# Causal attention inside a fused layer: value products of two key blocks together, and row maxima in other pieces

## The chip, the cores and the metric

The kernel runs on one core of a Trainium2 chip, as one program in one launch. The metric is device time in microseconds (us), the median of several executions.

## What is computed

A layer of three parts on x, 2 sequences of 2048 tokens with 256 features, in float32:

```
x = x + 0.5 * experts(layernorm(x), wg, W, b)        # 8 experts, top 1
x = x + attention(layernorm(x), Wq, Wkv, Wo)         # 16 heads of 16 features, causal
x = x + 0.5 * experts(layernorm(x), wg, W, b)
```

The attention is what the change touches:

```
sim = einsum('bhid,bhjd->bhij', q * dh ** -0.5, k)   # masked above the diagonal
m   = max(sim, axis=-1)
e   = exp(sim - m)
out = einsum('bhij,bhjd->bhid', e, v) / (sum(e) + 1e-8)
```

The maximum of each row is really computed. Scores would be too coarse with q and k rounded to bf16 once, so each is held as three bf16 parts, six products of parts are stacked along the contraction (96 rows), and three rows more carry the negated row maximum, in three bf16 parts too. One bf16 matmul with 99 rows then gives sim - m.

## The kernel before, in words

The stages follow one another: constants, experts (`moe`), projection (`project`), attention (`attend`), output product (`output`), experts. Only `project` and `attend` are touched.

**Groups.** Attention works in 8 groups of 4 heads of one sequence. Q and K of a group are in one of two sets of buffers, so that the next group's are there while one is computed. Group 0 is written out, groups 1 to 6 are three turns of a loop of two groups, group 7 is written out and has no next group.

**Units.** `UNITS` lists the 40 units of a group: window w of 512 queries (0 to 3) with key block kb of 128 keys, kb from 0 to 4w+3. The last four units of a window lie on the diagonal, and only 512, 384, 256 and 128 of the queries count there. The windows begin at units 0, 4, 12 and 24. A unit has two halves of two heads. For each half TensorE makes the transposed scores (L1144), two matmuls of up to 512 columns into a PSUM pair `score[half]`, and ScalarE makes the exponential (L950) of both at once into `ex`, a ring of four units. TensorE may write `score[half]` again when the exponential of that half of the unit before is done. On the diagonal GpSimd sets the masked triangle of `ex` to zero (L923). The product with the values (`pv`, L1109) is four float32 matmuls of 32 output rows, one for each head, each at its own quarter of the array; in the trace each shows as two, so a unit has eight. The 32 rows are 16 features and 16 copies of the sum of the exponentials. At a window's end ScalarE copies the sums (L937), TensorE turns them (L1092), and VectorE divides (L1014 to L1019).

**Jobs.** The row maxima have to be known before a group's scores with maxima are made. They come from another set of scores, query rows by keys (`chunk_scores`, L516), made from the same Q and K without the three rows. `CHUNKS` lists 160 chunks for a group: query tile t of 128 queries, one head, up to 512 keys. VectorE takes the maximum of a full chunk by a reduction (L526); a chunk on the diagonal, 128 to 512 wide, needs a mask added, by one instruction with an accumulator (L527). These go through `bank`, a ring of three PSUM banks: a job may be written when the job three before it has been read. Also jobs in that ring are the transposes of finished maxima (`rows`, L1083) and the turned windows.

**Order.** The order is made when the program is built. The stream of a group is its own last chunks and then the chunks of the next group up to 20 of the late ones (query tiles 12 to 15). The stream is dealt to the units by weight, a unit's being 96 plus its columns and a chunk's 64 plus its width. TensorE does a unit as: scores of half 0, one job, scores of half 1, one job, the product `pv` of the unit before, the unit's other jobs. VectorE does the jobs in the same order; five small instructions that split the finished maxima in three parts (`split`, L985 on) stand between its jobs. SP loads the finished rows into Q through DRAM.

The first group's chunks of tiles 0 to 11 are computed in `project`, between its products, with eight more. The weights of the three projections lie in `m.w` for the whole program and are loaded in the first `moe`, on ScalarE's queue.

```
for half in range(2):
    pe.wait_ge(exp_done, raised(g, 2 * NU, 2 * n - 1 + half))
    ...
    if todo:
        job(*todo.pop(0))
if n:
    pv(g, s, n - 1)
```

## Time and profile before

| | us |
|---|---|
| median of three runs | 1364.69 |
| lowest and highest | 1360.19, 1365.78 |
| span of the profiled execution | 1363.1 |
| one middle group of attention (769.29 to 874.80) | 105.51 |

The page gives the profiled execution's span and no separate time for it; it lies 1.6 us under the median of the runs. Attention runs from about 328 to 1182 us. A row of a timeline reads: start in us from the span's start, length in us, engine, line of the kernel, operation, what it writes and reads with its shape, how many instructions in a row; in brackets the idle time of the engine before it and what ended it. Rows that follow one another closely are merged, with their count. Matmuls overlap, so the time of one is read from start to start. PE is TensorE, PEld its weight loads, DVE VectorE, ACT ScalarE, POOL GpSimd, SPq the queue of SP.

### The profile page before, as it was taken

The page shows a single profiled execution, that of the slowest core. Times are in us where ns is not written, and L with a number is a line of the kernel's source. Part 1 is how long each engine was busy: PE and PEld are TensorE (multiplying, and loading weights), DVE is VectorE, ACT ScalarE, POOL GpSimd, SP SyncE. Part 2 cuts the span into 40 slices and gives each one's busy share as a digit, 9 for nine tenths or more (in the row PEclk, how much of TensorE's full clock was granted, in tenths as well). Part 3 has the DMA queues.
Part 4 walks back from the last instruction along what each step waited for, and adds up shares of the span by engine and source line. Part 5 has one row for each costly group of instructions (what it writes and reads, how often), then busy time and mean ns, then how long its engine had stood idle before and what let it go on. Part 6 is the DMA issues. An engine that isn't in the chain of part 4 may idle for free. (4 is left out here: it accounts for less than half of the span.)

```text
span 1363.1 us, 22915 instructions
## 1 busy us (share of the span) xinstructions
PE 1134.0 (83%) x6704; PEld 509.2 (37%) x6704; DVE 935.2 (69%) x2546; ACT 637.0 (47%) x761; POOL 347.2 (25%) x448
## 2 busy tenths in 40 slices
PE   3746086887999999999899999899999999889280
PEld 3745053443333333333233333233333332479270
DVE  5614164888888888888688888788888881075150
ACT  0211021221666666666566666566666668722010
POOL 1758435321110210210110101111011020014486
PEclk9768588997999999999899999999999999996595
DMA  9666534433230210110120020021021000043464
GB/s 316 225 180 94 113 115 155 158 135 103 83 139 4 71 41 3 62 49 1 47 69 1 31 78 7 11 80 25 3 72 40 3 1 2 12 150 118 159 90 55
DMA packets 88254, 105.74 MB, mean 78 GB/s; under 512 B 23624, under 2 KB 77601, under 8 KB 87848
## 3 DMA queue, kind: packets, MB, share of 16 engines
q1 hardware_dynamic: 74752, 87.17, 19.7%
q0 software_dynamic: 12288, 16.22, 6.9%
q8 instruction: 64, 1.05, 0.3%
q10 hardware_dynamic: 1088, 0.79, 0.2%
q14 instruction: 62, 0.51, 0.1%
HBM read 53.94 MB, written 50.86 MB: 77 GB/s over the span
## 5 line engine op out<-in xcount | busy, mean ns | idle before, releaser
L950 ACT ACTIVATE at_e<-at_s 128x1024 f32<-128x1024 f32 (+3 forms) x640 | 540.8, 896 | 302.7 <-PE at_s L1144 302.2
L526 DVE TENSOR_REDUCE pm<-at_b 128x1 f32<-128x512 f32 x714 | 470.5, 686 | 72.1 <-PE at_b L516 68.9
L516 PE MATMUL at_b<-k,q 96*128 96x512 bf16 (+3 forms) x1176 | 371.9, 357 | 13.0 <-DVE pm L527 4.1
L1144 PE MATMUL at_s<-q,k 99*128 99x512 bf16 (+3 forms) x1280 | 341.6, 351 | 12.3 <-issue 8.5
L1109 PE MATMUL at_o<-at_e,v 128*32 128x512 f32 (+3 forms) x2560 | 303.7, 544 | 0.0
L923 POOL TENSOR_SCALAR_AFFINE_SELECT at_e<-at_e 128x256 f32<-128x256 f32 x256 | 102.5, 407 | 567.2 <-ACT at_e L950 563.8
L527 DVE CUSTOM_DVE_ANT_0 at_junk<-at_b,maskneg 128x128 bf16<-128x128 f32 (+1 forms) x462 | 220.9, 485 | 33.7 <-PE at_b L516 27.2
L516 PEld LDWEIGHTS at_b<-k,q 96*128 96x128 bf16 x1176 | 97.0, 97 | 313.8 <-DVE pm L526 153.9
L1144 PEld LDWEIGHTS at_s<-q,k 99*128 99x128 bf16 x1280 | 116.5, 99 | 141.2 <-ACT at_e L950 49.0
L1109 PEld LDWEIGHTS at_o<-at_e,v 128*32 128x32 f32 x2560 | 51.5, 108 | 104.7 <-issue 97.4
L350 DVE TENSOR_TENSOR f_ye<-f_yp,f_be 128x512 f32<-128x512 f32 x32 | 22.1, 691 | 82.9 <-PE f_yp L491 70.0
L367 POOL DMA_INDIRECT slots<-f_rows,f_slot x64 | 63.0, 985 | 40.4 <-DVE f_slot L318 22.3
L415 ACT ACTIVATE f_xet<-f_xtp 128x1024 f32<-128x1024 f32 x16 | 16.4, 1023 | 95.5 <-PE f_xtp L477 95.5
L477 PE MATMUL f_xtp<-ident_f,f_xe 128*128 128x128 f32 x128 | 19.7, 310 | 47.2 <-DMA f_xe<-slots 47.2
L491 PE MATMUL f_yp<-f_we,f_xet 128*128 128x256 f32 x256 | 58.1, 382 | 0.0
L516 PE MATMUL pr_b<-k,q 96*128 96x512 bf16 (+3 forms) x104 | 34.5, 348 | 26.6 <-DMA k<-k_parts 9.1
L387 POOL DMA_INDIRECT out<-f_ye,f_xe x32 | 49.8, 1557 | 22.7 <-DVE f_ye L355 14.7
L387 POOL DMA_INDIRECT sum<-f_ye,f_xe x32 | 49.5, 1546 | 22.2 <-DVE f_ye L355 13.9
L682 PE MATMUL pr_xtp<-ident_f,pr_ring 128*128 128x128 f32 x64 | 10.1, 311 | 53.3 <-DVE pr_ring L198 53.3
L638 POOL TENSOR_TENSOR pr_parts<-pr_rest,pr_parts 128x1024 bf16<-128x1024 f32 x16 | 34.2, 2139 | 78.3 <-DVE pr_parts L594 78.2
L909 POOL COPY v<-at_vr 128x1024 f32<-128x1024 f32 x8 | 8.3, 1036 | 179.7 <-DMA at_vr<-values 179.7
L431 PE MATMUL f_xtp<-ident_f,f_rows 128*128 128x128 f32 x128 | 28.6, 417 | 26.9 <-DVE f_rows L198 26.9
(118 smaller groups left out, 932.7 us busy)
## 6 DMA issues: line engine op xcount, KB each, us to landing
slots<-empty SPq DMA_DIRECT2D x16, 516.0 KB, 8.8
f_xe<-slots SPq DMA_DIRECT2D x16, 516.0 KB, 7.2
q_parts<-pr_parts SPq DMA_DIRECT2D x8, 768.0 KB, 5.2
k_parts<-pr_parts SPq DMA_DIRECT2D x8, 768.0 KB, 3.7
q<-q_parts SPq DMA_DIRECT2D x32, 192.0 KB
k<-k_parts SPq DMA_DIRECT2D x32, 192.0 KB
X<-x SPq DMA_DIRECT2D x4, 1024.0 KB, 9.8
sum<-X SPq DMA_DIRECT2D x1, 4096.0 KB, 14.4
```

The costliest lines, as they stand in the source:

```text
L367: nc.gpsimd.indirect_dma_start(out=xs[:, :], out_offset=bass.IndirectOffsetOnAxis(ap=slot[:, i:i + 1], axis=0), in_=rows[:, i, :], in_offs ...
L387: nc.gpsimd.indirect_dma_start(out=target, out_offset=bass.IndirectOffsetOnAxis(ap=xe[:, e, t, D:D + 1].bitcast(I32), axis=0), in_=ye[:, e ...
L431: last = pe.transpose(xtp[:, b, c, t * P:(t + 1) * P], rows[:, i, c * P:(c + 1) * P], m.ident_f[:, :])
L491: last = pe.matmul(yp[:, u, t % 2 * D:(t % 2 + 1) * D], xet[:, e % 2, c, t * P:(t + 1) * P], weights[:, e, c, :], start=(c == 0), stop=(c ...
L516: return pe.matmul(bank[:, 0:width], m.Q[s][0:ROWS, w, h, t % BT * P:(t % BT + 1) * P], m.K[s][0:ROWS, c, h, 0:width], start=True, stop=True)
L526: return nc.vector.tensor_reduce(out, bank[:, 0:width], AX.X, ALU.max)
L527: return nc.vector.tensor_tensor_reduce(out=junk[:, 0:width], in0=bank[:, 0:width], in1=m.maskneg[:, WIN - width:WIN], scale=1.0, scalar=N ...
L638: nc.gpsimd.tensor_tensor(parts[:, s, n, 2, :], rest[:, s, n, :], parts[:, s, n, 1, :], ALU.subtract)\
L923: nc.gpsimd.affine_select(out=tri, in_=tri, compare_op=ALU.is_ge, fill=0.0, base=0, pattern=[[0, GH // 2], [1, P]], channel_multiplier=-1)\
L950: nc.scalar.activation(ex[n % ERING][:, 2 * half:2 * half + 2, off:WIN], score[half][:, :, off:WIN], ACT.Exp).then_inc(exp_done, 1)
L1109: last = pe.matmul(sums[32 * h:32 * h + 32, off:WIN], V[s][:, kb * GH + h, :], ex[n % ERING][:, h, off:WIN], start=(kb == 0), stop=(kb == ...
L1144: last = pe.matmul(score[half][:, h, off:WIN], K[s][:, kb // BT, hh, kb % BT * P:(kb % BT + 1) * P], Q[s][:, w, hh, off:WIN], start=True, ...
```

## The change

1. **Pairs of products.** `pv` is no longer done once a unit: at each even unit n TensorE does it for units n-2 and n-1, one after the other, and at odd units not at all. The last two of a group come at unit 0 of the next, or at the end.
2. **Pieces.** For tiles 12 to 15 of group 0 and all tiles of the other groups the maxima come in pieces of 512 columns each. A *full* piece is as before (one head, 512 keys, one matmul). The blocks of the diagonal window are taken one at a time with all four heads side by side, four matmuls of 128 columns in one bank: *beside* for a block left of the diagonal, one reduction to four maxima; *diagonal* for the block on it. A tile t has `GH * (t // 4)` full, t % 4 beside and one diagonal. A group has 96 full, 24 beside and 16 diagonal, 136 in all.
3. **Diagonal blocks.** ScalarE copies the bank to one of four SBUF tiles (`copies`), between its exponentials. GpSimd masks the copy. VectorE reduces it five jobs later or after (`fold`, `FOLD_LAG`). The bank is free after the copy.
4. **Placement.** `spread` deals the pieces over pairs of units, an odd one and the even one after it, by weight. The first piece of a pair's share goes behind the pair of products of the even unit before (place 2); of the rest two shares each go behind the two halves of the odd unit (places 0 and 1) and one share each behind those of the even one. ScalarE's copy of a piece stands behind the exponential of that half, for place 2 behind that of half 1.
5. **Weights.** The projections' weights lie in `project`'s own buffers and are loaded at its start, on ScalarE's queue.

```diff
+def pieces(t):
+    w, a = divmod(t, BT)
+    full = [("full", t, h, c) for h in range(GH) for c in range(w)]
+    before = len(full) * 3 // 4
+    return full[:before] + [("diagonal", t)] + full[before:] + [("beside", t, j) for j in range(a)]
...
+    j = a if kind == "diagonal" else piece[2]
+    for h in range(GH):
+        last = pe.matmul(bank[:, h * P:(h + 1) * P], m.Q[s][0:ROWS, w, h, a * P:(a + 1) * P],
+                         m.K[s][0:ROWS, w, h, j * P:(j + 1) * P], start=True, stop=True)
...
+    part = DIAGONAL_PART if kind == "diagonal" else WINS - 1 + piece[2]
+    return nc.vector.tensor_reduce(rows[:, :, part], values.rearrange("p (h k) -> p h k", h=GH), AX.X, ALU.max)
...
+def spread(columns, stream):
+    units = len(columns)
+    weight = [96 + c for c in columns]
+    ends = [sum(weight[:n + 1]) / sum(weight) for n in range(units)]
+    placed = [[] for _ in range(units)]
+    taken = 0
+    for last in range(0, units + 1, 2):
+        stop = len(stream) if last >= units - 1 else round(len(stream) * ends[last])
+        todo = stream[taken:stop]
+        taken = stop
+        spots = [(n, half) for n in (last - 1, last) if 0 <= n < units for half in range(2)]
+        first = last - 2 >= 0
+        share = [2, 2, 1, 1][-len(spots):] if last < units else [1, 1]
+        if first and todo:
+            placed[last - 2].append((2, *todo.pop(0)))
+        count = [len(todo) * sum(share[:k + 1]) // sum(share) for k in range(len(spots))]
+        for k, (n, half) in enumerate(spots):
+            placed[n] += [(half, *job) for job in todo[count[k - 1] if k else 0:count[k]]]
+    return placed
...
                         last.then_inc(scores_ready, 1)
-                        if todo:
-                            job(*todo.pop(0))
-                    if n == 1:
+                        jobs_at(half)
+                    if n == 2:
                         pe.wait_ge(v_laid, g + 1)
-                    if n:
-                        pv(g, s, n - 1)
-                    elif not first(g):
-                        pv(g - 1, 1 - s, NU - 1)
-                    while todo:
-                        job(*todo.pop(0))
+                    if n % 2 == 0:
+                        if n:
+                            pv(g, s, n - 2)
+                            pv(g, s, n - 1)
...
+                        for number, place, *job in unit:
+                            if is_copied(job) and min(place, 1) == half:
+                                copy(g, nxt, number)
...
-            if layer == 0:
-                for n, name in enumerate(("wq_t", "wk_t", "wv_t")):
-                    act.dma_start(m.w[:, n, :, :], io[name].rearrange("(c p) f -> p c f", p=P)).then_inc(m.w_loaded, 16)
...
+            for n, name in enumerate(("wq_t", "wk_t", "wv_t")):
+                act.dma_start(w[:, n, :, :], io[name].rearrange("(c p) f -> p c f", p=P)).then_inc(w_loaded, 16)
```

TensorE in group 0, window 3, before: two units, an odd and an even one. L1144 is the scores, L516 a chunk, L1109 a unit's value product.

```order
L1144 MATMUL at_s<-q,k 128x512 x2
L516 MATMUL at_b<-k,q 128x512
L1144 MATMUL at_s<-q,k 128x512 x2
L516 MATMUL at_b<-k,q 128x512
L1109 MATMUL at_o<-at_e,v 32x512 x4
L516 MATMUL at_b<-k,q 128x512 x2
L1144 MATMUL at_s<-q,k 128x512 x2
L516 MATMUL at_b<-k,q 128x512
L1144 MATMUL at_s<-q,k 128x512 x2
L516 MATMUL at_b<-k,q 128x128
L1109 MATMUL at_o<-at_e,v 32x512 x4
```

TensorE at the same place after the change, units 33 and 34. L1301 is the scores, L564 a beside or diagonal piece, L560 a full one, L1260 the value products.

```order
L1301 MATMUL at_s<-q,k 128x512 x2
L564 MATMUL at_b<-k,q 128x128 x4
L560 MATMUL at_b<-k,q 128x512
L1301 MATMUL at_s<-q,k 128x512 x2
L560 MATMUL at_b<-k,q 128x512 x2
L1301 MATMUL at_s<-q,k 128x512 x2
L560 MATMUL at_b<-k,q 128x512
L1301 MATMUL at_s<-q,k 128x512 x2
L560 MATMUL at_b<-k,q 128x512
L1260 MATMUL at_o<-at_e,v 32x512 x8
L560 MATMUL at_b<-k,q 128x512
```

The product that stood in the odd unit is now behind the even one; five jobs lie between the first and the fourth half. Of the 12 pairs with full width seven have five jobs there, the others six, or a window or rows job with them.

TensorE in the last group, window 3, where no jobs are left, before:

```order
L1144 MATMUL at_s<-q,k 128x512 x4
L1109 MATMUL at_o<-at_e,v 32x512 x4
L1144 MATMUL at_s<-q,k 128x512 x4
L1109 MATMUL at_o<-at_e,v 32x512 x4
L1144 MATMUL at_s<-q,k 128x512 x4
```

and after, at the same place:

```order
L1301 MATMUL at_s<-q,k 128x512 x8
L1260 MATMUL at_o<-at_e,v 32x512 x8
L1301 MATMUL at_s<-q,k 128x512 x8
L1260 MATMUL at_o<-at_e,v 32x512 x8
L1301 MATMUL at_s<-q,k 128x512 x8
```

Four halves now stand in a row, with nothing between them; the last group's own pieces end at unit 12.

ScalarE in group 0, from unit 24 on, after the change (before, only L950 and L937 stood there). L1053 is a copy, L1060 the window's sums.

```order
L1074 ACTIVATE at_e<-at_s 128x1024 x2
L1060 ACTIVATE at_osb<-at_o 128x512
L1074 ACTIVATE at_e<-at_s 128x1024 x4
L1053 ACTIVATE at_copies<-at_b 128x512
L1074 ACTIVATE at_e<-at_s 128x1024 x5
L1053 ACTIVATE at_copies<-at_b 128x512
L1074 ACTIVATE at_e<-at_s 128x1024 x5
L1053 ACTIVATE at_copies<-at_b 128x512
```

The first copy stands behind unit 26, the second between the two halves of unit 29, the third behind unit 31. In a group 4 of the 16 copies stand behind the first half of an odd unit: in units 5, 9, 15 and 29.

## Rows read from the trace of the kernel before

**Rows 1.** The page, section 1: busy time and share of each engine.
```profile
PE 1134.0 (83%) x6704; PEld 509.2 (37%) x6704; DVE 935.2 (69%) x2546; ACT 637.0 (47%) x761; POOL 347.2 (25%) x448
```
**Rows 2.** Stretches of two groups: length, busy of PE, PEld, DVE, ACT, POOL; clock.
```profile
769.29:874.80 105.51, 103.53 (x660) 35.25 (x660) 92.20 (x247) 69.08 (x84) 13.75 (x33) 1.00 0.13 38
...
1133.00:1170.10 37.10, 35.36 (x220) 7.98 (x220) 0.85 (x3) 32.59 (x38) 3.20 (x8) 1.00 0.00 1
```
**Rows 3.** Timeline of TensorE, mid-loop: start us, us, what, count.
```profile
608.71 0.85 PE L1109 MATMUL at_o<-at_e,v 128*32 128x384 f32 x8
609.49 0.29 PE L1144 MATMUL at_s<-q,k 99*128 99x128 bf16 x2
609.61 0.38 PE L516 MATMUL at_b<-k,q 96*128 96x512 bf16 x1
609.83 0.28 PE L1144 MATMUL at_s<-q,k 99*128 99x128 bf16 x2
...
610.83 0.60 PE L1144 MATMUL at_s<-q,k 99*128 99x512 bf16 x2
611.27 0.38 PE L516 MATMUL at_b<-k,q 96*128 96x512 bf16 x1
```
**Rows 4.** Timeline of all engines, mid-loop, last window.
```profile
857.40 0.38 PE L516 MATMUL at_b<-k,q 96*128 96x512 bf16 x1
...
857.63 1.28 DVE L526 TENSOR_REDUCE pm<-at_b 128x1 f32<-128x512 f32 x2
857.71 1.07 PE L1109 MATMUL at_o<-at_e,v 128*32 128x512 f32 x8
858.71 0.60 PE L516 MATMUL at_b<-k,q 96*128 96x512 bf16 x2
859.15 0.60 PE L1144 MATMUL at_s<-q,k 99*128 99x512 bf16 x2
...
859.78 1.94 ACT L950 ACTIVATE at_e<-at_s 128x1024 f32<-128x1024 f32 x2 [0.90 <-PE at_s L1144]
```
**Rows 5.** Timeline of ScalarE in the group of rows 2.
```profile
771.11 0.60 ACT L937 ACTIVATE at_osb<-at_o 128x512 f32<-128x512 f32 x1
771.59 1.53 ACT L950 ACTIVATE at_e<-at_s 128x768 f32<-128x768 f32 x2
...
799.29 1.96 ACT L950 ACTIVATE at_e<-at_s 128x1024 f32<-128x1024 f32 x2
...
825.44 1.51 ACT L950 ACTIVATE at_e<-at_s 128x768 f32<-128x768 f32 x2 [0.91 <-PE at_s L1144]
```
**Rows 6.** Groups of instructions by form: busy, mean ns, idle before.
```profile
L526 DVE TENSOR_REDUCE pm<-at_b 128x1 f32<-128x512 f32 x714 | 470.5, 686 | 72.1 <-PE at_b L516 68.9
L950 ACT ACTIVATE at_e<-at_s 128x1024 f32<-128x1024 f32 x448 | 435.0, 1024 | 223.6 <-PE at_s L1144 223.3
...
L516 PEld LDWEIGHTS at_b<-k,q 96*128 96x128 bf16 x1176 | 97.0, 97 | 313.8 <-DVE pm L526 153.9 <-DVE pm L527 105.9 <-issue 8.4
L527 DVE CUSTOM_DVE_ANT_0 at_junk<-at_b,maskneg 128x512 bf16<-128x512 f32 x116 | 78.4, 685 | 15.3 <-PE at_b L516 12.7 <-issue 2.6
...
L950 ACT ACTIVATE at_e<-at_s 128x768 f32<-128x768 f32 x64 | 48.8, 813 | 24.7 <-PE at_s L1144 24.7
...
L527 DVE CUSTOM_DVE_ANT_0 at_junk<-at_b,maskneg 128x128 bf16<-128x128 f32 x114 | 32.5, 285 | 7.7 <-PE at_b L516 5.8 <-issue 1.0 <-DVEq L1007 0.3
```
**Rows 7.** Timelines of ScalarE, then TensorE, last group, no jobs left.
```profile
1135.31 3.90 ACT L950 ACTIVATE at_e<-at_s 128x1024 f32<-128x1024 f32 x4 [0.33 <-PE at_s L1144]
1139.54 3.37 ACT L950 ACTIVATE at_e<-at_s 128x1024 f32<-128x1024 f32 x4 [0.33 <-PE at_s L1144]
...
1141.54 0.50 PE L1144 MATMUL at_s<-q,k 99*128 99x384 bf16 x2 [0.23 <-ACT at_e L950]
```
**Rows 8.** Timeline: the loads of X in the projection, its first product.
```profile
161.48 5.51 SPq L731 DMA_DIRECT2D X<-sum  x4
...
180.63 1.91 PE L712 MATMUL pr_qp<-pr_xt,w 128*128 128x512 f32 x2
```

More of the change, by code:

```diff
@@ L779, in attend, with columns, insert, is_copied @@
         first_unit = [n for n, (w, kb) in enumerate(UNITS) if kb == 0]
-        def share(costs):
-            return [sum(costs[:k + 1]) / sum(costs) for k in range(len(costs))]
-        stream = ([("own", k) for k in range(EARLY_CHUNKS + AHEAD, NC_)] + [("next", k) for k in range(EARLY_CHUNKS + AHEAD)])
-        unit_end = share([96 + min(WIN, (w + 1) * WIN - kb * P) for w, kb in UNITS])
-        jobs = [[] for _ in range(NU)]
-        for job, end in zip(stream, share([64 + CHUNKS[k][3] for _, k in stream])):
-            jobs[next(n for n in range(NU) if unit_end[n] >= end - 1e-9)].append(job)
-        def unit_of(job):
-            return next(n for n in range(NU) if job in jobs[n])
-        SPLIT_LATE, SPLIT_EARLY = unit_of(("own", NC_ - 1)), unit_of(("next", EARLY_CHUNKS - 1))
-        jobs[SPLIT_LATE + 2].insert(2, ("rows", False))
-        jobs[SPLIT_EARLY + 2].insert(2, ("rows", True))
+        def columns(n):
+            w, kb = UNITS[n]
+            return min(WIN, (w + 1) * WIN - kb * P)
+        stream = [("own", p) for p in LATE[AHEAD:]] + [("next", p) for p in EARLY + LATE[:AHEAD]]
+        jobs = spread([columns(n) for n in range(NU)], stream)
+        def unit_of(job):
+            return next(n for n in range(NU) if any(j[1:] == job for j in jobs[n]))
+        def insert(n, job):
+            at = sum(1 for j in jobs[n] if j[0] < 2)
+            jobs[n].insert(min(at, 2), (1, *job))
+        SPLIT_LATE, SPLIT_EARLY = unit_of(("own", LATE[-1])), unit_of(("next", EARLY[-1]))
+        insert(SPLIT_LATE + 2, ("rows", False))
+        insert(SPLIT_EARLY + 2, ("rows", True))
         for w in range(-1, WINS - 1):
-            jobs[first_unit[w + 1] + 3].append(("window", w))
+            last = jobs[first_unit[w + 1] + 3]
+            last.append((max([j[0] for j in last], default=1), "window", w))
         PER_GROUP = sum(len(u) for u in jobs)
-        BEFORE = EARLY_CHUNKS + AHEAD - PROJECTED + 1
+        before = LATE[LAST_CHUNKS:AHEAD]
+        BEFORE = len(before) + 1
+        def is_copied(job):
+            return job[0] in ("own", "next") and job[1][0] == "diagonal"
         def listed(nxt):
@@ L809, in listed @@
             for unit in jobs:
-                kept = [j for j in unit if nxt or j[0] in ("own", "window") or j == ("rows", False)]
+                kept = [j for j in unit if nxt or j[1] in ("own", "window") or j[1:] == ("rows", False)]
                 out.append([(number + k, *j) for k, j in enumerate(kept)])
@@ L931, in _, with copy @@
         def _(act):
+            def copy(g, nxt, number):
+                n = copies_before(g, nxt, number) + (0 if g is None else COPIES_BEFORE)
+                if not (g is None or first(g)) or n >= COPIES:
+                    act.wait_ge(folded, copies_done(g, nxt, number) - (COPIES - 1))
+                act.wait_ge(job_ready, jobs_done(g, number + 1))
+                nc.scalar.activation(copies[:, n % COPIES, :], bank[number % RING][:, :], ACT.Copy).then_inc(copied, 1)
             def window_out(g, w, job):
@@ L959, in _ @@
             act.sem_inc(pv_done, 1)
+            for number, job in enumerate(kinds(None, True)):
+                if is_copied(job):
+                    copy(None, True, number)
             groups(act, step)
@@ L1054, in step @@
                         split_between(n, k)
+                for number, at, p in to_fold:
+                    fold(g, nxt, at, number, p)
             for k in range(5):
[L1057 to L1062 removed]
+                split(0, 0, True, k, None, None, None)
+            for number, job in enumerate(kinds(None, True)):
+                if job[0] == "rows":
+                    rows_out(None, True, number, True)
+                elif not is_copied(job):
+                    piece(None, 0, number, job[1])
+            for number, job in enumerate(kinds(None, True)):
+                if is_copied(job):
+                    fold(None, True, 0, number, job[1])
             groups(dve, step)
```

214 lines of the change are left out of this document (142 added, 72 removed).

## Prediction, made before the changed kernel ran

> **What bounds the kernel now.** I read the page first, then stretches of time, groups by form, and the order of single instructions.
>
> The page shows TensorE busy for 83% of the span, VectorE 69%, ScalarE 47% [rows 1]. These are means over stages. One attention group in mid-loop, 769.29 to 874.80, lasts 105.5 us at full clock, with TensorE busy for 103.5, VectorE 92.2, ScalarE 69.1 and GpSimd 13.8 [rows 2]. So TensorE's order of work sets the pace, and VectorE is close behind. In the last group nothing is left for VectorE (0.85 of 37.1 us), and ScalarE is busy 32.6 of 37.1 [rows 2]: there the exponentials are as tight as TensorE.
>
> A busy TensorE need not be a working one, so I work out its own need from starts. A job's 512-column matmul is followed by the next start after 0.22, two score matmuls of 512 take 0.44, two of 128 take 0.12 [rows 3]. A unit's probability-value batch takes 1.00 from its start to the next instruction [rows 4] at 512 columns and 0.78 at 384 [rows 3]: 0.22 for 128 columns, with 0.12 fixed. Before it the gap after a job is 0.31 instead of 0.22 [rows 3, 4], 0.09 more. A batch therefore has 0.21 that is not columns. A group has 544 blocks of 128 columns of scores and as many for the maxima, at 0.055: 59.5 us. The 40 batches have 136 blocks of 0.22 and 40 times 0.21: 38.3. Four turned windows (16 matmuls) and the rows add about 2. The sum is close to 100, so TensorE loses some 5.5 us of each group to waits. Much of it lies at units 13 to 20, where the narrow pieces of the next group come: those four pairs of units take 26.15 us [rows 5], while the same count gives 23 (8 score matmuls 1.76, 8 to 9 jobs' columns 1.75, two batches 2.18 in a pair, and the rows and a window).
>
> **The change, part by part, for one middle group (seven of eight).**
>
> *Batches in pairs.* 20 of 40 entries and exits go. A pair saves at least the 0.09 of entry and at most the 0.21 fixed; since some of the 0.12 is the first weights of a batch, I take 0.18. 20 times 0.18 is **-3.6** (bounds -1.8 and -4.2).
>
> *Row maxima in other pieces.* 64 matmuls of 128 to 512 columns become 160 of 128 columns, over the same columns. Such a matmul takes 0.060, not 0.0545 [rows 3]: 96 more of them, **+0.6**. The upper bound is a weight load in line: 0.097 each [rows 6], so 160 times 0.043 or +6.9. The row has 0.12 for two with both loads in it, and decides for the low end. The Trainium skill ("TensorE: Matmul & The Clock Gate", section on the back-to-back issue gap) says that a real stream of load and 128-column matmul is spaced by about 81 ns; by it this term would be an estimated 4.3 us and the total about 28 us more. This case's 0.12 for two disagrees with it.
>
> *VectorE.* 64 masked maxima go: busy 0.285 to 0.685 by width [rows 6], stepping some 0.08 faster, since two reductions of 0.686 [rows 6] take 1.28 [rows 4]; mean step 0.40, 25.9 in all. 40 reductions of 0.60 come: 24.0. VectorE has 1.9 less to do, 16 of the 40 hold no bank of the ring, and all pieces are equal. Against that, a pair of batches is 2.0 us in which at most three banks (1.8) feed VectorE, and the first pieces of the next group have four diagonal blocks close together, whose folds come behind each other. Of the 5.5 lost I let **-2** come back (bounds -5.5 and +1.5).
>
> *ScalarE's copies.* Sixteen, each 0.48 in the stream (771.11 to 771.59) [rows 5]: 7.7 us on an engine with 36 us free, so their sum costs nothing; where they stand does, next. The masking falls on GpSimd, busy 13.8 of 105.5 us [rows 2]: even at 2 us for each of the 16 blocks it has room, and the fold comes five jobs later.
>
> *The new wait.* Scores of a half need the exponential of the same half one unit before. Exponentials start 0.63 after their score matmuls (859.15 to 859.78) [rows 4]; two take 1.94 [rows 4], the second starting 0.92 after the first; one alone takes 1.02 [rows 6]; a matmul follows the end by 0.06 (1139.54 plus 1.94, then 1141.54) [rows 7]. Before, a batch of 1.09 stood in every unit and hid this. Now an odd unit and the even one after it run without any: half, two jobs, half, two jobs, half, one job, half. TensorE comes to the fourth half after 3 times 0.44 and 5 times 0.22, 2.42 us; the second exponential lets it go at 0.63 + 0.92 + 1.02 + 0.06 = 2.63. Wait 0.21. Seven of the 12 full pairs have five jobs there, the others six or a window: **+1.5**. In the four pairs of 384 and 256 columns the third half waits too: score to exponential 0.52 (0.63 less the 0.11 that two matmuls of 384 are shorter), then 0.81 [rows 6] and 0.06 give 1.39 against 1.10 for TensorE; the fourth half comes at 0.52 + 0.70 + 0.81 + 0.06 = 2.09 against 1.83. Together 0.55 a pair: **+2.2**. A copy of a job placed after the first half of an odd unit stands ahead of the second exponential: four of the 16, each 0.48: **+1.9**. Lower bound for all three: 0, if TensorE would wait for a bank there anyway. Behind the waiting matmul stand its jobs, and VectorE waits for those.
>
> Sum: -3.6 + 0.6 - 2 + 5.6 = +0.6, times seven **+4**.
>
> **The last group.** From unit 13 on there are no jobs to fill the odd-even stretch. Before, four exponentials come every 4.23 us (1135.31 to 1139.54) [rows 7]. Now: halves at 0, 0.44, then 0.63 + 1.02 + 0.06 = 1.71, then 2.63; 0.44 more, then the pair of batches, 0.09 + 1.00 + 0.91 = 2.00. A pair lasts 5.07 us, 0.84 more, in ten full pairs: 8.4. With two batches left at the end instead of one, **+9** (bounds +6 and +12).
>
> **Projection.** Its weights are now asked for when the stage begins (161.48) and first used at 180.63 [rows 8]. By the code they are 0.8 MB, and X's four loads of 1 MB each are issued within the same 5.51 us [rows 8]; sharing may hold up the first of X: **+1** (0 to +2). The early pieces of the first group are computed there as before.
>
> Sum: +4 + 9 + 1 = +14 on a span of 1363.1, so 1377. The span lies 1.6 under the median of the runs shown, 1364.69; with that around it the forecast is **1379 us**. A measurement of this kernel tells about 0.5% from no change, 7 us.
>
> **Rivals.**
> 1. *The new waits fall into old ones.* If VectorE's bank waits and ScalarE's waits are the same time, and equal pieces free the ring, a group costs TensorE's 97 plus some 3.5: 100.5, five less, times seven -35; with +10 for the rest 1340. For it: VectorE has 13 idle us a group, ScalarE 36. Against: the wait of 0.21 is worked out with no bank wait in it, and TensorE has nothing to do in it.
> 2. *VectorE becomes the bound.* TensorE's gain turns into waits for maxima; a group shrinks by little more than VectorE's own 1.9, say 1.2. Seven times that cancels most of the last group: 1366. For it: VectorE is busy 92 of 105.5. Against: its waits today are bunched.
> 3. *Copies and windows hold the ring.* The reverse of 1: a bank waits until ScalarE has done an exponential and the copy, and a turned window behind three jobs waits for the reduction before it. At 0.15 in each of the 20 pairs it is +3 a group, seven times 21: 1400. For it: one odd unit in four has a window or rows job. Against: the walk above finds a bank free in time in a plain pair. It decides once a bank is held beyond three jobs' 0.66 and a half's 0.44.
> 4. *Weight loads in line*, 0.097 each: +6.3 more a group, 1423. The 0.12 speaks against it; the skill's spacing, named above, would give an estimated 1407.
>
> **Chances.** Forecast 0.42; rival 1 0.27; rival 2 0.18; rival 3 0.10; rival 4 0.03. The likeliest case alone holds 1368 to 1391, the spread of its terms. The range goes down to rival 1 and up to rival 3: **1340 to 1401**. Faster by over 0.5% (under 1358): rival 1 and a little of 2, 0.30. Within 0.5%: most of 2 and the low end of the forecast, 0.20. Slower: 0.50.
>
> **What would show it.** In mid-loop a group at 105 to 107 us; batches of two units at 1.9 us, not 2.0 plus an entry; idle of the score matmuls put down to the exponentials rising from near nothing to 4 or 5 us a group; four small matmuls of a piece within 0.24; in the last group four exponentials every 5.1 us. I am wrong if a middle group falls to 101 or less (the waits coincide), if the last group is not longer (the walk is wrong), or if the pair of batches takes over 2.1 us.

## The result, and the profile after

The changed kernel takes 1412.49 us (median of 4 runs, 1409.17 to 1412.84) beside 1364.01 for the kernel before on the same chip (4 runs, 1360.19 to 1365.78). The ratio is 1.0346, 95% interval 1.0325 to 1.0367. I had forecast 1379 in a range of 1340 to 1401: the sign was right, the size was not. The sign rested on the last group and the projection (+10 of the forecast's +14); of a middle group it said +0.6.

First the page of the changed kernel, the spans' first line and busy times, beside [rows 1]:

```profile
span 1411.1 us, 23697 instructions
PE 1129.8 (80%) x7400; PEld 558.4 (40%) x7400; DVE 922.3 (65%) x1908; ACT 692.1 (49%) x877; POOL 422.2 (30%) x564
```

The span is 48.0 us longer, yet TensorE is busy 4 us less and VectorE 13 us less. ScalarE and GpSimd have the copies and masks as new work (+55 and +75 us) and are still idle for half of the span and more. So the time lies in waits.

Next, stretches of both kernels with the columns of [rows 2]. In each fence the first is the same group, from its first exponential to the next group's first (a turn of the loop's branch in it); the changed kernel's second is a piece of the last group like that of [rows 2]. The kernel before:

```profile
769.29:879.30 110.01, 104.12 (x663) 35.56 (x664) 92.33 (x248) 69.08 (x84) 13.75 (x33) 1.00 0.13 36
```

The changed kernel:

```profile
790.10:903.80 113.70, 102.85 (x759) 41.08 (x758) 90.55 (x160) 76.81 (x101) 24.30 (x50) 1.00 0.12 35
...
1178.00:1222.00 44.00, 35.34 (x224) 9.19 (x220) 0.85 (x3) 31.47 (x39) 5.00 (x13) 0.96 0.00 1
```

VectorE's work in a group fell by 1.8 us (the prediction: 1.9) and the group grew by 3.7. So VectorE stands idle 5.5 us more. Who waits for whom is in the list of waits over 480 to 1080 us (engine and result, who it waits for, us in total, times, longest). Before:

```profile
DVE pm L526 <- PE at_b L516: 54.0, 112, 5.1
DVE at_junk L527 <- PE at_b L516: 25.4, 52, 0.9
PEld at_s L1144 <- ACT at_e L950: 13.2, 27, 0.6
```

After:

```profile
DVE pm L576 <- PE at_b L560: 79.1, 110, 4.1
...
DVE pm L578 <- PE at_b L564: 30.2, 34, 1.5
PEld at_s L1301 <- ACT at_e L1074: 25.3, 51, 1.0
...
PEld at_b L564 <- ACT at_copies L1053: 5.8, 10, 1.0
...
PEld at_b L560 <- ACT at_copies L1053: 5.0, 5, 1.0
```

VectorE's waits for a filled bank grew from 79.4 to 109.3 us in 600, about 14.5 to 20.7 a group. The score matmuls' row for exponentials doubled, 2.4 to 4.8 a group. That row is idle time of the weight loads, and part of it passes while TensorE still works on products; a stricter count stands further down.

How both come about can be read in one timeline, mid-loop (start us, us, engine, line, what, count, idle before and its end):

```profile
804.51 1.94 ACT L1074 ACTIVATE at_e<-at_s 128x1024 f32<-128x1024 f32 x2
...
805.33 1.92 PE L1260 MATMUL at_o<-at_e,v 128*32 128x512 f32 x16
805.34 0.68 DVE L578 TENSOR_REDUCE pm<-at_copies 128x4 f32<-128x512 f32 x1
...
805.93 0.68 DVE L578 TENSOR_REDUCE pm<-at_b 128x4 f32<-128x512 f32 x1
...
807.18 0.39 PE L560 MATMUL at_b<-k,q 96*128 96x512 bf16 x1
...
807.61 1.94 DVE L576 TENSOR_REDUCE pm<-at_b 128x1 f32<-128x512 f32 x3 [0.99 <-PE at_b L560]
...
808.04 1.94 ACT L1074 ACTIVATE at_e<-at_s 128x1024 f32<-128x1024 f32 x2 [1.60 <-PE at_s L1301]
...
809.00 0.10 PEld L560 LDWEIGHTS at_b<-k,q 96*128 96x128 bf16 x1 [0.41 <-DVE pm L576]
```

The pair of batches runs from 805.33 to 807.18, 1.85 us. VectorE finishes what is in the banks 1.0 us before the first new one is full; ScalarE stands for 1.60. Then TensorE fills one bank after another, 0.22 of its time each against 0.6 of VectorE's, and ahead of the fifth job its weight load waits 0.41 for VectorE. So a second bill follows the first: once work is there, VectorE still takes 0.6 a piece, and what it lost is not made good.

In the last group there is only the pattern of exponentials and products. ScalarE's and TensorE's rows, beside [rows 7]:

```profile
1175.17 3.77 ACT L1074 ACTIVATE at_e<-at_s 128x1024 f32<-128x1024 f32 x4 [1.31 <-PE at_s L1301]
...
1176.25 0.60 PE L1301 MATMUL at_s<-q,k 99*128 99x512 bf16 x2 [0.74 <-ACT at_e L1074]
1177.16 0.60 PE L1301 MATMUL at_s<-q,k 99*128 99x512 bf16 x2 [0.31 <-ACT at_e L1074]
...
1177.70 1.92 PE L1260 MATMUL at_o<-at_e,v 128*32 128x512 f32 x16
```

Two halves wait, 0.74 and 0.31, and ScalarE waits 1.31 for the scores behind a pair of batches. From starts of the exponentials, four take 5.09 us, where [rows 7] had 4.23 and the walk had given 5.07.

**A ruler for the rest.** I take the start of ScalarE's first exponential in every second unit (1, 3, 5 to 39, and 1 of the next group), for each such pair the median over groups 1 to 6, which leaves the loop's branch out, and call the sum of the 20 medians a *middle group*. Group 0 is given from its first exponential to group 1's, the last from the start of its first exponential to the start of its last. All of the table, and every "group" below, is worked out in this way from the traces. Pairs are named by their first unit:

```
pair           1    3    5    7    9   11   13   15   17   19   21   23   25   27   29   31   33   35   37   39   sum
before      4.17 4.36 5.49 5.95 4.26 3.74 6.96 6.87 6.37 5.94 3.96 3.96 5.72 6.38 5.54 5.96 5.67 5.96 4.84 3.88 106.0
after       4.29 4.84 5.96 6.63 4.79 5.01 7.02 6.24 5.74 6.30 4.29 3.91 5.85 7.33 6.17 5.70 5.85 6.31 4.71 3.98 110.9
e9          4.33 4.31 5.96 5.81 4.79 4.57 5.81 6.24 5.69 5.59 4.29 3.65 5.47 6.21 6.17 5.70 5.46 5.71 4.29 3.93 104.0
e11         3.85 4.33 5.41 5.95 4.17 3.74 6.83 6.27 6.10 5.57 3.96 3.96 5.47 6.01 5.51 5.84 5.67 5.97 4.13 3.88 102.6
e14         3.66 5.05 5.38 6.77 3.97 4.73 5.84 5.98 5.63 5.59 3.96 4.60 4.94 6.53 5.78 5.84 5.46 6.29 4.17 4.24 104.4
```

Where the 48.0 us lie, group by group: group 0 from 106.7 to 114.6 (+7.9), groups 1 to 6 together +24.3, the last from 83.9 to 96.8 (+12.9), the start of attention +0.8, and what comes after the last exponential +2.1.

Six middle groups at +4.9 would be +29.4, not +24.3. The loop's branches took about 5 us less after the change. TensorE stands for each of them, busy 0.5 to 1.4 of the 3.4 us ahead of these stretches, and in them the granted clock is 0.50 of full, 1.2 GHz (columns of [rows 2]). The kernel before, 17.0 us of it:

```profile
657.40:667.60 10.20, 8.60 (x32) 2.46 (x33) 3.80 (x7) 4.26 (x5) 1.63 (x4) 0.50 0.09 27
879.30:886.10 6.80, 6.80 (x29) 1.75 (x26) 3.80 (x7) 4.26 (x5) 1.63 (x4) 0.50 0.11 28
```

The changed kernel, 10.2 us:

```profile
674.90:681.70 6.80, 5.61 (x29) 2.24 (x30) 1.98 (x4) 2.97 (x4) 1.45 (x3) 0.50 0.02 5
903.60:907.00 3.40, 3.40 (x18) 1.39 (x20) 1.97 (x3) 2.54 (x3) 0.76 (x2) 0.51 0.01 5
```

A trace is one execution, and how long the clock stays down varies between them: e13 had 3.4 us of it and spent 5.4 beyond six middle groups, the kernel before 14.6. So this part of the difference need not be the change's, and the table leaves it out.

**Where TensorE is held up.** For each TensorE instruction in units 1 to 39 of groups 1 to 6 I take the time since the start of the one ahead of it, less the shortest usual time of the same two neighbours (the 5th percentile). The rest, summed, is delay; ahead of a job it is a bank that is not free, ahead of scores an exponential that is not done. In us a group:

```
                 before  after    e1    e2    e3    e5    e7    e9   e10   e11   e12   e13   e14
ahead of jobs       4.0    9.8   6.3  11.8   4.8   5.4   5.2   3.0   2.8   1.5   1.5   8.2   2.8
ahead of scores     0.6    2.9   0.9   0.7   2.8   3.4   0.6   4.2   0.6   0.5   0.8   2.5   0.8
```

Of the two, the banks are the larger bill of the change: +5.7 a group, beside +2.2 for the exponentials.

### The profile page after: what moved, and what is told of

Its sections match the earlier page's. It is cut to its first block and busy times, and to the rows that moved or that the text cites. A ratio compares the mean times of both kernels' runs of the same rounds, so it can differ in the third digit from the quotient of the medians.

```text
span 1411.1 us, 23697 instructions
## 1 busy us (share of the span) xinstructions
PE 1129.8 (80%) x7400; PEld 558.4 (40%) x7400; DVE 922.3 (65%) x1908; ACT 692.1 (49%) x877; POOL 422.2 (30%) x564
## 5 line engine op out<-in xcount | busy, mean ns | idle before, releaser
L576 DVE TENSOR_REDUCE pm<-at_b 128x1 f32<-128x512 f32 x712 | 459.6, 684 | 114.5 <-PE at_b L560 111.3
L1301 PE MATMUL at_s<-q,k 99*128 99x512 bf16 (+3 forms) x1280 | 342.5, 351 | 31.9 <-ACT at_e L1074 19.9
L560 PE MATMUL at_b<-k,q 96*128 96x512 bf16 x712 | 263.5, 392 | 24.5 <-DVE pm L576 6.0
L1260 PE MATMUL at_o<-at_e,v 128*32 128x512 f32 (+3 forms) x2560 | 270.6, 540 | 0.4 <-POOL at_e L1030 0.4
L1017 POOL TENSOR_SCALAR_AFFINE_SELECT at_copies<-at_copies 128x512 f32<-128x512 f32 x116 | 73.9, 637 | 417.7 <-ACT at_copies L1053 414.5
L1030 POOL TENSOR_SCALAR_AFFINE_SELECT at_e<-at_e 128x256 f32<-128x256 f32 x256 | 103.0, 408 | 294.5 <-ACT at_e L1074 291.7
L1301 PEld LDWEIGHTS at_s<-q,k 99*128 99x128 bf16 x1280 | 107.7, 99 | 129.4 <-ACT at_e L1074 67.7
L560 PEld LDWEIGHTS at_b<-k,q 96*128 96x128 bf16 x712 | 68.9, 97 | 193.8 <-DVE pm L576 105.9
L578 DVE TENSOR_REDUCE pm<-at_b 128x4 f32<-128x512 f32 x174 | 116.5, 687 | 38.5 <-PE at_b L564 38.5
L564 PE MATMUL at_b<-k,q 96*128 96x128 bf16 x1160 | 112.8, 221 | 16.2 <-DVE pm L578 7.9
L564 PEld LDWEIGHTS at_b<-k,q 96*128 96x128 bf16 x1160 | 79.1, 98 | 105.4 <-DVE pm L576 28.5
L1260 PEld LDWEIGHTS at_o<-at_e,v 128*32 128x32 f32 x2560 | 67.4, 110 | 128.5 <-issue 88.4
L1053 ACT ACTIVATE at_copies<-at_b 128x512 f32<-128x512 f32 x116 | 69.7, 601 | 22.8 <-PE at_b L564 22.6
L578 DVE TENSOR_REDUCE pm<-at_copies 128x4 f32<-128x512 f32 x116 | 78.6, 678 | 1.5 <-DVE at_mr L1136 1.4
```

Source lines behind the costliest of these rows:

```text
L560: return pe.matmul(bank[:, :], m.Q[s][0:ROWS, w, h, a * P:(a + 1) * P], m.K[s][0:ROWS, c, h, :], start=True, stop=True)
L564: last = pe.matmul(bank[:, h * P:(h + 1) * P], m.Q[s][0:ROWS, w, h, a * P:(a + 1) * P], m.K[s][0:ROWS, w, h, j * P:(j + 1) * P], start=Tru ...
L576: return nc.vector.tensor_reduce(rows[:, h, c:c + 1], values, AX.X, ALU.max)
L578: return nc.vector.tensor_reduce(rows[:, :, part], values.rearrange("p (h k) -> p h k", h=GH), AX.X, ALU.max)
L1017: nc.gpsimd.affine_select(out=copies[:, number % COPIES, :], in_=copies[:, number % COPIES, :], compare_op=ALU.is_ge, fill=NEG, base=0, pa ...
L1030: nc.gpsimd.affine_select(out=tri, in_=tri, compare_op=ALU.is_ge, fill=0.0, base=0, pattern=[[0, GH // 2], [1, P]], channel_multiplier=-1)\
```

## The experiments

All are timed in three rounds beside the kernel before on the same chip. Ratios are to that, with their 95% intervals.

**e1, products again one unit at a time in the changed kernel:**

```diff
-                    if n % 2 == 0:
-                        if n:
-                            pv(g, s, n - 2)
-                            pv(g, s, n - 1)
+                    if n:
+                        pv(g, s, n - 1)
```

> The changed kernel with the value product of one unit behind each unit, as before; pieces, copies and placement stay. Theory A (the pairs cost the time: the fourth half waits for the exponential, and VectorE starves during a pair and is waited for afterwards): the last group falls back from 96.8 us to about 84, and a middle group from 111 to 106 or less, in spite of 20 more entries and exits; total 1355 to 1370. Theory B (the pieces and ScalarE's copies cost the time): only the last group comes back, middle groups stay at 111 or rise to 114; total 1395 to 1420.

Measured 1391.09 us, 1.0188 (1.0153 to 1.0224). Middle group 108.6, last 86.4, against 110.9 and 96.8. The pairs cost 10.4 in the last group (1.65 of it by a slower clock, see the end) and only 2.3 in a middle one; more than half of the loss is elsewhere. Neither theory had this: a middle group of 108.6 lies between them.

**e2, the kernel before with the pairs alone** (the reverse of e1's edit):

> The kernel before with nothing changed but the pairs of value products. Theory A: slower than before, the last group +10 to +13 us, a middle group +3 to +8 (fewer jobs stand between the halves than in the changed kernel, since its placement is not there); total 1395 to 1430. Theory B: middle groups faster by 2 to 4 us, last group +13; total 1350 to 1362.

1421.29 us, 1.0411 (1.0385 to 1.0438): worse than the whole change. Middle group 112.8, last 94.9. Alone, the pairs cost 6.8 a middle group and 11.0 in the last, so the rest of the change softens the pairs. This is what theory A had forecast. The trace has VectorE waiting 85.2 us for banks of whole blocks over 480 to 1080 (54.0 before), and TensorE's waits for exponentials did not grow (ahead of scores 0.7 a group, before 0.6):

```profile
DVE pm L526 <- PE at_b L516: 85.2, 92, 3.0
...
PEld at_s L1144 <- ACT at_e L950: 5.3, 19, 0.4
```

The exponentials' wait, my 5.6 us term, was 5.3 us in all 600. With VectorE late, TensorE is late for its banks, and the exponential is done by the time the scores come.

**e3, no copies in the changed kernel; diagonal blocks are reduced from their banks:**

```diff
         def is_copied(job):
-            return job[0] in ("own", "next") and job[1][0] == "diagonal"
+            return False
```

> The changed kernel without ScalarE's copies, GpSimd's masks and the folds: VectorE reduces the diagonal piece straight from its bank. The mask of the diagonal blocks is left out, so the maximum is taken over masked keys too. Theory A: copies cost only where they stand before a second exponential, 2 to 3 us a group; total 1390 to 1405. Theory B: most of the loss is theirs; middle groups back to 106 or less, total 1360 to 1380.

1379.52 us, 1.0112 (1.0083 to 1.0142). Middle group 106.6: the copies with their masks and folds cost 4.3, although VectorE reads as many blocks. The whole lies where theory B had it. The kernel leaves out the mask of the diagonal blocks.

**e4, single products in the last group alone.** 

> The changed kernel with pairs in groups 0 to 6 and single products in the last group. If the walk of the last group is right (four halves in a row wait for the exponentials, 5.09 us instead of 4.23 for two units), the last group falls from 96.8 to 84 to 86 us and nothing else moves; total 1400 to 1402. If the last group's time comes from its pieces or copies, it stays within 3 us of 96.8.

1403.41 us, 1.0273 (1.0246 to 1.03); middle 110.9, last 86.5. The last group's 10.3 are the pairs' own, with the slower clock of pair 25 in them.

**e5, VectorE's fold of a copy reads 8 of a head's 128 keys:**

```diff
-                piece_maximum(nc, m, s, p, copies[:, n % COPIES, :]).then_inc(folded, 1)
+                nc.vector.tensor_reduce(rows[:, :, DIAGONAL_PART],
+                                        copies[:, n % COPIES, :].rearrange("p (h k) -> p h k", h=GH)[:, :, 0:8],
+                                        AX.X, ALU.max).then_inc(folded, 1)
```

> The changed kernel with ScalarE's copies and GpSimd's masks in place, but the fold reduces only the first 8 keys of each head's block instead of 128, so some row maxima come out too small. Without copies a middle group was 4.3 us shorter. Theory F (VectorE's 16 folds are the loss: work for a copied piece falls behind other reductions): most of the 4.3 comes back, a middle group 107 to 108.5, total 1385 to 1395. Theory H (the copy holds its bank behind exponentials, and stands ahead of exponentials): a middle group stays at 110 to 111, total 1403 to 1413.

1386.22 us, 1.0159 (1.0141 to 1.0177); middle group 107.4, so 3.5 came back. That fits VectorE as the limit, but it is no proof that the folds stand badly: it takes work from VectorE, and e3 gained more with that work left in. The copies still held their banks here. e13 to e15 take this up.

**e6, the turned windows one unit earlier, in the third place:**

```diff
-            last = jobs[first_unit[w + 1] + 3]
-            last.append((max([j[0] for j in last], default=1), "window", w))
+            jobs[first_unit[w + 1] + 2].append((2, "window", w))
```

> The changed kernel with each turned window moved from the odd unit (place 1, behind two reductions, ahead of the next scores) to place 2 of the even unit before it, behind the pair of products. Theory A1 (a window job there holds TensorE until VectorE has caught up): the pairs from unit 3, 7 and 27 shrink by 0.4 to 1 us each, group 0 loses most of its extra 3 us at unit 3; total 1392 to 1402. If the window costs its 1.2 us wherever it stands: total 1409 to 1415.

1415.5 us, 1.0376 (1.0357 to 1.0394); middle group 111.1. The pairs of units that lost their window shrank by 0.2 to 0.5 (3, 7, 15, 27), and those that got one (1, 5, 13, 25) grew by 0.4. The window costs about the same anywhere; its place is not the cause.

**e7, single products and the jobs dealt evenly:** e1's edit and

```diff
-        share = [2, 2, 1, 1][-len(spots):] if last < units else [1, 1]
+        share = [1, 1, 1, 1][-len(spots):] if last < units else [1, 1]
```

> One product behind each unit and the pieces dealt 1:1:1:1 over the four halves of two units instead of 2:2:1:1. If the dealing, which was made for pairs, is what keeps single products at 108.6 us a middle group: 106 to 107.5, total 1372 to 1383. If copies and folds keep it there: 108 to 109, total 1386 to 1395.

1373.22 us, 1.0054 (1.0034 to 1.0074); middle group 106.7, 1.9 less than e1. Dealing 2:2:1:1 belongs to pairs; without them it bunches VectorE's reads for nothing.

**e8, e1 and e3 together.** 

> One product behind each unit, and the diagonal piece reduced straight from its bank; the mask of the diagonal blocks is left out. If pairs and copies add up (2.3 and 4.3 us a middle group, 10.4 in the last group): middle group 104 to 104.8, total 1354 to 1360, under the kernel before. If they are the same waits: middle group 106 or more, total 1366 to 1372.

1368.17 us, 1.0023 (0.9988 to 1.0059); middle group 105.8. The savings do not add up: 2.3 and 4.3 singly, 5.1 together, so in part they remove the same waits. The mask is left out here too.

**e9, the changed kernel with halved reads; e10, e7 with the same; e11, the kernel before with the same.** The edit, of e9:

```diff
-        return nc.vector.tensor_reduce(rows[:, h, c:c + 1], values, AX.X, ALU.max)
+        return nc.vector.tensor_reduce(rows[:, h, c:c + 1], values[:, 0:HEAD], AX.X, ALU.max)
```

> The changed kernel, with every reduction of the attention's row maximum, from banks and from copies, over the first half of its columns alone (256 of 512, or 64 of 128 keys a head). It leaves out half of the keys of the maximum. VectorE then has some 40 us less to do in a group and bounds nothing. Theory V, that VectorE's reductions are all that keeps the paired products from paying in the middle groups: a group falls from 110.9 to about 103 (106.0 of before, less 3.6 for the pairs, plus 0.6 for the small matmuls), the last from 96.8 to 96 or 97, the whole to about 1355. Theory W, that the waits for exponentials behind a pair of batches are real and stay (5.6 us a group in the prediction's walk): a group stays at 106 to 108, the whole at 1376 to 1390, and e5's 107.4 is then already nearly the floor.

> e7 (single products, jobs dealt evenly) with the same halved reductions, which leaves out half of the keys of the maximum. If VectorE still bounds e7's groups of 106.7, they fall to 103 to 105 and the whole to 1345 to 1360. If e7 stands at TensorE's own time (before's 106.0 plus 0.6 for the small matmuls), nothing moves: 106 to 107, 1369 to 1374. Beside e9 it prices the pairs with VectorE out of the way: by theory V e9 is 3 us a group below this one in the middle and 10 above it in the last group, by theory W it is 1 to 3 above it in the middle too.

> The kernel before with each reduction of the attention's row maximum over the first half of its columns, which leaves out half of the keys of the maximum. TensorE was busy 103.5 of a group's 105.5 us. If VectorE's 92 of 105 us were hidden, nothing moves: 1362 to 1365, a group 105 to 106. If VectorE was already a part of what bounded the kernel before, by its waits in the crowded pairs of units (those of 6.9 us), these pairs shrink: a group of 103 to 104, the whole 1345 to 1355.

e9 1361.02 us, 0.9973 (0.9958 to 0.9987), groups 104.0 and 93.8. e10 1353.33, 0.9915 (0.9887 to 0.9943), groups 104.0 and 84.2. e11 1344.11, 0.9846 (0.981 to 0.9882), groups 102.6 and 83.6. Three things follow. VectorE was no cover in the kernel before but part of its bound, 3.4 us a group. In the changed kernel it is 6.9, and TensorE's delay ahead of jobs fell by nearly as much, 9.8 to 3.0. And with VectorE light, pairs and single products give the same middle group, 104.0: what a pair saves it gives back to exponentials (ahead of scores 4.2 in e9, 0.6 in e10; the two differ in the dealing too). Theory V had expected e9 at 103 and 3 below e10, theory W at 106 to 108 and 1 to 3 above it. The level is near V's; the waits for exponentials are real, as W has it, and the pairs pay nothing. e11's group, measured like the two above:

```profile
757.70:863.90 106.20, 101.90 (x664) 35.36 (x663) 61.85 (x248) 69.08 (x85) 13.80 (x33) 1.00 0.13 38
```

30 us less for VectorE gave 3.8 here (110.01 to 106.20).

**e12, e8 with the even dealing.** 

> e8 (single products, diagonal blocks reduced from their banks without the mask, which leaves the mask of the maximum out) with the jobs dealt evenly over the spots of a pair of units. e7 showed even dealing to be worth 1.9 us a group beside the copies. If it is worth that here too, a group falls from 105.8 to 104 and the whole from 1368 to 1353 to 1357, below the kernel before: then the other portions of the row maximum alone are a gain, and only the mask's price stands against it. If e8 was at TensorE's own time, nothing moves: 1365 to 1369.

1349.54 us, 0.9886 (0.9853 to 0.9918); groups 103.0 and 84.3. The other pieces, without the mask and the copies, are a gain of 3.0 a group, with VectorE's busy time as in the changed kernel (90.83 of 106.20):

```profile
761.60:867.80 106.20, 102.52 (x760) 39.31 (x759) 90.83 (x160) 69.12 (x85) 13.98 (x34) 1.00 0.12 37
```

**e13, e14, e15, where the diagonal blocks stand.** e7 and e12 differ in the copies alone, 3.7 us a group. In e7's timeline:

```profile
806.12 0.69 PE L564 MATMUL at_b<-k,q 96*128 96x128 bf16 x8
...
807.06 1.03 ACT L1074 ACTIVATE at_e<-at_s 128x1024 f32<-128x1024 f32 x1
...
807.96 1.10 ACT L1053 ACTIVATE at_copies<-at_b 128x512 f32<-128x512 f32 x2
...
808.63 0.40 PE L564 MATMUL at_b<-k,q 96*128 96x128 bf16 x4 [0.57 <-ACT at_copies L1053]
```

A bank filled before 806.81 is copied only at 807.96, behind the exponential, and TensorE, three jobs on, wants it: its matmuls stand 0.57 (the 1.6 in e14's expectation adds the 1.07 of the weight load, which is the same time). All three kernels below are complete, and have these two edits; e13 is the changed kernel with them, e14 is e7 with them, e15 is e14 with `FOLD_LAG` 2 in place of 5:

```diff
+TURN = [("beside", 1, 0), ("beside", 2, 0), ("beside", 2, 1), ("diagonal", 0), ("beside", 3, 0), ("beside", 3, 1),
+        ("diagonal", 1), ("beside", 3, 2), ("diagonal", 2), ("diagonal", 3)]
-EARLY = [p for t in range(EARLY_T) for p in pieces(t)]
+EARLY = TURN + [p for t in range(BT, EARLY_T) for p in pieces(t)]
...
+        for n, unit in enumerate(jobs):
+            d = [j for j in unit if j[2][0] == "diagonal" and j[2][1] != 0]
+            if d:
+                unit.remove(d[-1])
+                unit.insert(sum(1 for j in unit if j[0] < 2), (2, *d[-1][1:]))
```

> The changed kernel, complete, with two edits of where diagonal blocks stand. The six beside pieces and four diagonal ones of the first window are interleaved so that no two copies follow at once, and the last diagonal piece of each unit is issued in its third place, after the products, when the unit's second exponential is over. Theory H, that copies cost because a bank waits for a copy queued behind an exponential: TensorE's waits for copies (0.5 to 1.6 us each in about six places of a group) go, and a group falls from 110.9 to 107 to 109, the whole to 1383 to 1400. Theory F, that it is VectorE's 687 ns for each copy, which stay: 110 to 111, 1405 to 1413.

> e7 (single products, even dealing), complete, with the same two edits. In e7's trace TensorE waits for a copy's bank 1.6 us at 808.63, and 0.4 to 1.0 at 779.24, 832.71, 840.67, 863.68 and 875.92. Theory H: some 3 us of a group go, from 106.7 to 103.5 to 105, and the whole to 1350 to 1362, below the kernel before. Theory F: 106 to 107, 1368 to 1374.

> e14 with each copy reduced two jobs after its own instead of five. If the place of VectorE's reduction of a copy does not matter, as e14. If the copy is not masked by then (copy 0.48 and mask 0.64 us, two jobs take about 1.4), VectorE waits for it and a group is 1 to 3 us longer than e14's.

e13 1402.45 us, 1.0292 (1.0253 to 1.033), groups 110.1 and 95.1. e14 1357.93, **0.9958** (0.9936 to 0.9979), groups 104.4 and 85.4: the one complete kernel here that is faster than the kernel before, by 0.4%. e15 1369.55, 1.0034 (1.0008 to 1.0059), groups 105.7 and 85.6.

With single products theory H holds for 2.3 of the 3.7 us; which of the two edits brings it was not separated. In e7's list of waits TensorE's weight loads wait 18.4 and 9.1 us for copies over 480 to 1080; in e14's there is no such row, and the delay ahead of jobs fell from 5.2 to 2.8 a group. In the paired kernel the edits bring 0.8 a group only, where theory H had expected 2 to 4. But there they did not do away with the waits: e13's list still has 6.6 and 0.8 us for copies (5.8 and 5.0 above), and VectorE's share in the delay is larger. So how much of the 4.3 of e3 is the bank held by a copy, and how much VectorE's reading, is open in the changed kernel; e5 moved 3.5 of it by the reading alone. e15 shows a cost of its own, the expected one and of the expected size, VectorE waiting for GpSimd's mask, 28.0 us in 600:

```profile
DVE pm L580 <- POOL at_copies L1025: 28.0, 54, 0.8
```

## Why the prediction was wrong

Single edits lead from one kernel to the other, and each step is a difference of two measured middle groups:

```
step                                    kernel    middle  last    whole
kernel before                           before    106.0   83.9    1364
other pieces, dealt evenly, no mask     e12       103.0   84.3    1350
+ copies, masks and folds               e7        106.7   84.9    1373
+ dealing 2:2:1:1                       e1        108.6   86.4    1391
+ products in pairs                     after     110.9   96.8    1412
```

The order matters, since the savings don't add up (e8, and e2 against e1), but the whole does.

- **The batches** were right to 0.06: 1.85 us for a pair where I had 1.91, so a pair saves 0.24, not 0.18, and the term is -4.8 and not -3.6.
- **The small matmuls** were right: a piece of four takes 0.23 from its start to the next.

```profile
801.88 0.39 PE L564 MATMUL at_b<-k,q 96*128 96x128 bf16 x4
802.11 0.38 PE L560 MATMUL at_b<-k,q 96*128 96x512 bf16 x1
```

  The Trainium skill ("TensorE: Matmul & The Clock Gate", the section on the back-to-back issue gap) has 81 ns for each in a sustained stream with weight loads, and 56 ns for one alone. The 0.23 for four is 57.5 ns with the loads in it, so this case's trace agrees with the second. Rival 4 is out. (Its estimate by the spacing of 81 ns should have been some 26 us more and 1405, not 28 and 1407: 4.3 in place of 0.6, seven times.)
- **The last group** was right in its mechanism. Four exponentials take 5.09 (5.07 forecast). +9 became +12.9: 10.4 for the pairs by e1, where 8.4 and one batch were forecast. Of the 10.4, 1.65 is the slower clock in pair 25, told below. The other 2.5 lie in the first units, where own pieces are still read.
- **The exponentials' wait** was walked rightly where nothing else waits: pair 17, a plain one with five jobs before its fourth half, two after it and one behind the batches, takes 5.74, and my walk gives 2.63 + 0.44 + 2 times 0.22 + 2.00 + 0.22 = 5.73. But it was not 5.6 in sum: the delay ahead of scores is 2.2 us more a group. With VectorE light it is 3.7 more (4.2 in e9, 0.5 in e11), so part of it coincided with waits for banks. With VectorE light (e9 against e11) batches, small matmuls and exponentials together cost 1.4, where my terms without VectorE's give 2.6. This is rival 1 in part.
- **VectorE is the step that failed.** I let 2 us of a group come back, with a worst case of +1.5. The halved reads price it: 6.9 after, 3.4 before, so +3.5. I counted its work, 1.9 less, which the windows confirm to 0.1, and took its 13 idle us as room. They are not. As I read the timeline, three banks of 0.6 are all that can stand between the two engines, 1.8 us, and a longer gap is lost for good; no run changed the number of banks, so the depth itself is argued and not tested. I named the pair of batches as such a gap ("2.0 us in which at most three banks (1.8) feed VectorE") and gave it no term of its own, where the timeline shows 0.99 lost in one pair of units. The banks are not all full when the batches begin, and one of them may hold a block for ScalarE, which feeds VectorE nothing. Over a group the list of waits has 6.2 us more of this (20.7 less 14.5), and TensorE's delay ahead of jobs is 5.7 more. The +3.5 is the difference of two trials in which all reads are halved, the folds of copies with them; it overlaps with the copies' price below.
- **The copies** were sorted under ScalarE, four of 16 at 0.48, +1.9. With masks and folds they cost 3.7 to 4.3 by e3 and by e7 against e12. With single products 2.3 of that is another reason: while a copy waits behind an exponential its bank is gone from the ring. That is rival 3's mechanism, to which I gave 0.10, at +3 a group. In the changed kernel the same edits brought 0.8, and the split stays open (e13).
- **The dealing** had no term at all. It puts two thirds of a pair's jobs into the odd unit, ahead of the batches. With single products it costs 1.9 (e1 against e7), without copies 2.8 (e8 against e12); beside the pairs, for which it is laid out, it was not priced.
- **Projection** +0.8 for +1, but this is no confirmation: attention starts at 336.9 to 338.5 us in the three traces with the projection of before, at 337.7 to 342.2 in the 14 with the changed one. What comes after the last exponential, 185.1 us before and 187.2 after, I had at no change. The code there is the same, and over all 17 traces it takes between 181.8 and 187.5, so 2 us of it are scatter of single executions.
- **Group 0** grew by 7.9, 3.0 more than a middle group. Pair 3 takes 6.75 there (4.59 before), and the changed kernel's row for a stretch in it, with the columns of [rows 2], shows the lower clock:

```profile
350.60:354.00 3.40, 3.40 (x25) 1.57 (x18) 1.32 (x2) 2.34 (x4) 0.00 (x0) 0.50 0.26 81
```

  The clock fell there in six traces (after, e1, e3, e4, e5, e14), and their pair 3 takes 6.75 to 7.31; in the other eleven, seven of them with the same null job at the same place, it stayed at full between 350 and 354 us and the pair takes 3.61 to 6.03. TensorE had been busy 1.91 of the 3.4 us ahead of the fall. So the clock accounts for this pair in the changed kernel, and not the null job (a window job left empty, as there is no window before it) that stands in it.

Rival 2, VectorE as the bound, came nearest to the cause but with the wrong sign for it: less work for an engine does not mean less time when it is supplied less evenly. e2, which changes the pairs alone, shows that most plainly: with VectorE's work as before, its group is 6.8 longer, and the delay ahead of jobs goes from 4.0 to 11.8.

## What to carry to other kernels

An engine that is fed through a short ring should be taken to have slack only up to the ring's depth: compare each gap in its supply with the ring's contents (here three banks, 1.8 us, against 1.85 us of a pair), not its busy share with the span. Halving its work in a trial kernel prices that slack in one run (20.7 us here, on an engine that the page had at 69%). And when a second engine frees a ring's slot, place its step where nothing is queued ahead of it: such a placement turned +0.54% into -0.42% (e7, e14). And a trace is one execution: look at the granted clock of a stretch before its time is put down to the code.

## What the runs showed of the hardware beside this

In the last group of the changed kernel's profiled run the granted clock was 0.50 of full, 1.2 GHz, for 3.4 us. The stretches around it and in it, with the columns of [rows 2]:

```profile
1190.30:1193.70 3.40, 3.40 (x17) 0.50 (x10) 0.00 (x0) 1.08 (x2) 0.00 (x0) 0.50 0.00 0
1186.00:1190.00 4.00, 2.58 (x20) 0.58 (x12) 0.00 (x0) 4.00 (x6) 0.00 (x0) 1.00 0.00 0
1194.00:1198.00 4.00, 3.39 (x24) 1.24 (x25) 0.85 (x3) 3.66 (x4) 0.00 (x0) 1.00 0.00 0
```

TensorE had been busy 2.58 of the 4 us ahead of it, waiting for exponentials. Pair 25 took 6.76 us there and 5.11 in e2, e3, e9 and e13, whose last groups run the same pattern at full clock: 1.65 us. The clock fell at the same pair in e5 and in e6, again for 3.4 us (pair 25: 6.75 and 7.16, the latter with a window job in it). So it fell in three of the seven traces whose last group has pairs, and in none of the ten whose last group has single products. What decides between the seven is not shown.
